# The last 320 edges of a two-layer graph network, laid tile by tile, with three gathers for them in place of eight

## The chip, the cores and the metric

The kernel runs on one core of a Trainium2 chip. The metric is the device time of one execution in microseconds (us), median of the timed runs. The engines are PE (TensorE, matmuls), DVE (VectorE), ACT (ScalarE), POOL (GpSimd) and SP (SyncE, which here only starts DMAs). Each runs its own queue of instructions, and they wait for each other with semaphores.

## The reference

There are 6250 nodes with 256 features and 200000 edges, sorted by their destination `dst`. All is float32.

```
# layer 0
e   = edge_attr @ W_edge + b_edge                  # 200000 x 128 @ 128 x 256
msg = relu(x[src] + e)
agg = segment_sum(msg, dst)                        # sum per destination node
h   = relu(((1 + eps) * x + agg) @ W1 + b1) @ W2 + b2
h   = relu(batchnorm(h))                           # over the nodes
x   = layernorm(x + h)
# layer 1, attention with 4 heads of 64
z   = x @ W                                        # per head
e   = leaky_relu(es[src] + ed[dst])                # es, ed: z times att, per head
e   = where(e == 0, -1000, e)
a   = softmax of e over the edges of one dst
out = layernorm(x + segment_sum(a * z[src], dst))
```

Per edge, a row of a table is fetched by its source: a row of `x` (256 numbers) in layer 0, a row of `z_tab` (256 of z and 4 of es) in layer 1.

## The kernel before, in words

The edges, padded to 200704, are cut into 196 groups of 1024. A group lies on chip as 128 partitions by J = 8 tiles: edge 8 p + j of the group sits on partition p in tile j. The rows of a group are fetched by eight indirect DMAs (gathers) that POOL issues, one for each tile; each fetches one row per partition (`gather`, L405 to L410). The buffers `rows` and `idx` form a ring of RING = 4 slots, u = 0 to 3; group g uses slot g mod 4 in round i = g // 4 of ROUNDS = 49. Each gather adds 16 to the semaphore `rows_in[u]`, so that DVE waits for 16 * 8 * (i + 1) before it reads the rows of round i (L845, L1169).

The last group, number 195, holds only 320 edges. In the order above they sit on 40 partitions, in all eight tiles. POOL's loop has its last round written out (`peeled=1`), so there the group number is a Python integer, and `filled(g)` cuts the eight gathers to 40 partitions. The padding edges have a destination behind the last node.

A window of 128 nodes takes the sum of a group: DVE writes a one-hot matrix of each edge's node, PE multiplies it with the rows (eight tiles, one sum in PSUM), ACT copies the sum, PE turns it and DVE adds it to the accumulator. The kernel has several versions of each layer, chosen by values that it computes. For these inputs it runs the version for one window per group in both layers: `single0_...` in layer 0, and in layer 1 the functions with `fast=True`.

Layer 0, per group: SP loads the indices and the edge attributes; POOL issues four gathers, waits for the edge products of two groups earlier, and issues four more (`single0_gathers`). PE multiplies the edge attributes by `w_edge` (L1022). DVE waits for the rows, adds the bias to them (L1145) and, once PE is through, the edge products (L1150), writes the one-hot matrix (L1156) and adds the turned window of two groups earlier (L1164), for which it first loads the window's place with a `value_load` (L1161). ACT applies the ReLU (L1094). PE sums (L1030) and turns (L1039) one and two groups later. PE starts the edge products of a group when DVE has added those of the group before. POOL may start group g's gathers once group g - 4 is summed.

When all edges of a chunk of 448 nodes are in, the engines finish its nodes between two rounds (L1055, L1063, L1181, L1185). After the last group come the last chunks, the batch norm, the layer norm and the projection to z. POOL clears the accumulator in that time (L1339), behind a wait for layer 0's matmuls.

Layer 1, per group: DVE reduces the destination's scores (L840), adds the turned window of three groups earlier (`finish`: a `value_load` at L881, L867, L868, a drain at L885), waits for the rows (L845), scores the edges (L846 to L854), waits for ACT's exponential, multiplies the rows by it (L953), and writes the two one-hot matrices (L876, L912). PE sums a group one group later (L683). Chunks of nodes are finished between two rounds here too (L586 to L623 on DVE). The engines run their loops with hardware registers; a `value_load` is a load of a number from on-chip memory into such a register.

SP reads `rows_in` too: it reloads the index list of a slot when that slot's gathers are through, and after layer 0 it loads the first four lists of layer 1.

Of the kernel before, what the change touches and what calls it, by code (L numbers as in the profile page):

```python
# [22 lines left out]
ALU = mybir.AluOpType  # L23
# [4 lines left out]
I32 = mybir.dt.int32  # L28
# [11 lines left out]
GROUPS = -(-EDGES // GROUP)  # L40
EPAD = GROUPS * GROUP
RING = 4
ROUNDS = GROUPS // RING
# [27 lines left out]
def build(nc, t):  # L71
    with ExitStack() as ctx:
# [65 lines left out]
        is_early = sb("is_early", [1, 2, CHUNKS + 1])  # L138
        single = sb("single", [1, 1], I32)
        zero_f = sb("zero_f", [P, 1])  # L140
        node_ends = sb("node_ends", [1, 2, CHUNKS + 2], I32)
# [200 lines left out]

        def filled(g):
            return -(-(EDGES - (GROUPS - 1) * GROUP) // J) if isinstance(g, int) and g == GROUPS - 1 else P

# [11 lines left out]
        def pass_loads(sp, L, layer, fast=False):  # L357
# [21 lines left out]
            def body(i, u, g):  # L379
                if layer == 0 and first_round(i):  # L380
                    return
                if not first_round(i):
                    sp.wait_ge(L.rows_in[u], 16 * J * (i + again))
                if not (fast and first_round(i)):
                    sp.dma_start(idx[:, u, :], t["src_idx"][g]).then_inc(L.idx_in[u], 16)
                if layer == 0:
                    sp.wait_ge(L.edge_done, PAIRS * (g - RING + 1))
                    sp.dma_start(edge_in[:, u, :], t["edge_t"][g]).then_inc(L.edge_in[u], 16)
                elif fast:
                    load_ends(i, u, g)  # L390
                else:
                    if not first_round(i):
                        sp.wait_ge(L.group_done, g - RING + 1)
                    sp.dma_start(expo[:, u, :], expo_tab[g]).then_inc(L.edge_in[u], 16)
            rounds(sp, body)
            if layer == 0:
# [8 lines left out]

        def gather(L, table, width, u, count=P, tiles=range(J)):
            for j in tiles:
                nc.gpsimd.indirect_dma_start(  # L408
                    rows[0:count, u, j, 0:width], None, table,
                    bass.IndirectOffsetOnAxis(ap=idx[0:count, u, j:j + 1], axis=0)).then_inc(L.rows_in[u], 16)  # L410

        def pass_gathers(pool, L, layer, begun=False):
            table, width = (t["x"], D) if layer == 0 else (z_tab, ROW)
            again = int(layer == 1 and not begun)

            def body(i, u, g):
                summed = layer == 1 and begun
                if not first_round(i):
                    pool.wait_ge(L.agg_ready if summed else L.group_done, g - RING + 1)
                    pool.sem_inc(passed, 1)  # L420
                pool.wait_ge(L.idx_in[u], 16 * (i + again) + 16)
                if not first_round(i):
                    pool.sem_inc(passed, 1)
                gather(L, table, width, u, filled(g))
            rounds(pool, body, begun=begun, peeled=1)
# [406 lines left out]
        def pass_vector(dve, L, layer, fast=False):  # L832
            window_base = dve.alloc_register(f"window_base{layer}{fast}")

            def score_edges(i, u, g):
# [7 lines left out]
                else:  # L843
                    dve.drain()
                dve.wait_ge(L.rows_in[u], 16 * J * (i + 1))  # L845
                dve.tensor_tensor(js(score[:, 0, :]), js(score[:, 2, :]), rows[:, u, :, D:ROW], ALU.add)  # L846
# [157 lines left out]
        def single0_gathers(pool):  # L1004
            def body(i, u, g):
                pool.wait_ge(layer0.agg_ready, g - RING + 1)
                pool.sem_inc(passed, 1)
                pool.wait_ge(layer0.idx_in[u], 16 * i + 16)
                pool.sem_inc(passed, 1)
                gather(layer0, t["x"], D, u, filled(g), range(J // 2))  # L1010
                pool.wait_ge(edges_done, g - 1)
                pool.sem_inc(passed, 1)
                gather(layer0, t["x"], D, u, filled(g), range(J // 2, J))
            rounds(pool, body, begun=True, peeled=1)
# [124 lines left out]
        def single0_vector(dve):  # L1139
# [28 lines left out]
            def body(i, u, g):  # L1168
                dve.wait_ge(layer0.rows_in[u], 16 * J * (i + 1))  # L1169
                add_bias(u)  # L1170
# [52 lines left out]
        def _(sp):  # L1223
# [20 lines left out]
            with sp.If(one_window < 1):  # L1244
                pass_loads(sp, layer0, 0)
            with sp.Else():
                single0_loads(sp)
# [16 lines left out]
            for u in range(RING):  # L1264
                sp.wait_ge(layer0.rows_in[u], 16 * J * ROUNDS)
                sp.dma_start(idx[:, u, :], t["src_idx"][u]).then_inc(layer1.idx_in[u], 16)
# [17 lines left out]
            with sp.If(bounded < 1):  # L1284
# [7 lines left out]
                with sp.Fori(0, GROUPS // 2) as i:  # L1292
                    for u in range(2):
                        g = i * 2 + u
                        sp.wait_ge(s_rows[u], 2 * 16 * J * i)
                        sp.dma_start(idx[:, u, :], t["src_idx"][g]).then_inc(s_idx[u], 16)
                        sp.dma_start(idx[:, 2 + u, :], t["dst_idx"][g]).then_inc(s_idx[u], 16)
# [208 lines left out]
        def _(dve):  # L1506
# [12 lines left out]
            dve.memset(ln_eps[:, :], LN_EPS)  # L1519
            dve.memset(bn_eps[:, :], BN_EPS)  # L1520
            dve.memset(acc[:, 0, :], 0.0)

# [269 lines left out]
```

## Time and profile before

| | |
|---|---|
| time, median of 3 runs | 4083.08 us (4081.65 to 4084.0) |
| time of the profiled execution | 4083.67 us |
| its span, first to last instruction | 4081.8 us |
| mean granted TensorE clock | 0.875 of full speed |
| PE busy | 2932.1 us (72%), 12812 instructions |
| DVE busy | 2657.0 us (65%), 4473 |
| ACT busy | 737.6 us (18%), 1302 |
| POOL busy | 3022.2 us (74%), 3229 |
| gathers of layer 0 (L408, rows of x) | 1568, the first starts at 2.8 us, the last at 1971.6 |
| gathers of layer 1 (L408, rows of z_tab) | 1568, the first starts at 2077.6 us, the last at 4050.5 |

Times in the rows are in us from the span's start, unless marked ns. A row of a timeline gives the start, the length, engine, line and operation, what it writes from what, how many instructions are merged, and in brackets how long the engine was idle just before and what ended that. "issue" is idle time in which the engine waited for nothing that the profile shows. DVEq and ACTq are the sequencers of DVE and ACT, which carry out register operations, loads into registers and drains. A matmul of 32-bit numbers counts as two, so the eight tiles of a group make x16.

### The profile page before, as it was taken

What the parts mean: (1) busy time and instruction counts of PE and PEld (TensorE: products, weight loads), DVE (VectorE), ACT (ScalarE), POOL (GpSimd) and SP (SyncE); (2) the same over time, 40 slices, a digit from 0 to 9 for tenths busy, and PEclk for the clock granted to TensorE, in tenths of its full rate; (3) what the DMA queues carried; (4) which work ended last, traced back from release to release, by engine and by line L of the source; (5) the groups of instructions that cost most, each with busy time, mean ns of one, the idle gap of its engine ahead of it and who ended that gap; (6) DMA issues with size and microseconds to landing.
All of it is one profiled execution on the core that took longest, in us unless ns stands there. A gap on an engine that the chain in (4) does not pass through costs nothing.

```text
span 4081.8 us, 51066 instructions
## 1 busy us (share of the span) xinstructions
PE 2932.1 (72%) x12812; PEld 2312.8 (57%) x12813; DVE 2657.0 (65%) x4473; ACT 737.6 (18%) x1302; POOL 3022.2 (74%) x3229
## 2 busy tenths in 40 slices
PE   6778778778788888888866666666666666666665
PEld 5666666666666666666644444445444445454544
DVE  6655666656666666666556666666766777677777
ACT  2222222222222222222420000000101111111112
POOL 7777777777777777777467777777777777777775
PEclk9999999999999999999987777877878887777777
DMA  5555555555555555555365555555555555555554
GB/s 183 161 158 156 157 160 162 160 157 160 161 160 167 160 160 155 166 166 165 106 167 158 158 158 157 161 164 159 162 158 162 162 162 166 159 168 163 163 163 119
DMA packets 321268, 650.03 MB, mean 159 GB/s; under 512 B 149824, under 2 KB 170538, under 8 KB 321226
## 3 DMA queue, kind: packets, MB, share of 16 engines
q0 software_dynamic: 150272, 413.00, 35.7%
q1 hardware_dynamic: 164681, 230.37, 18.6%
q10 hardware_dynamic: 6272, 6.19, 0.5%
q8 instruction: 14, 0.23, 0.0%
q14 instruction: 29, 0.23, 0.0%
HBM read 636.22 MB, written 13.08 MB: 159 GB/s over the span
## 4 chain that ended last, share of the span: by engine, by line
POOL 26%; PE 24%; issue 18%; DVE 16%; DMA 7%; ACT 4%; DVEq 3%; ACTq 0%; POOLq 0%; SPq 0%
POOL rows L408 26%; PE psum L1022 12%; DVE rows L1150 7%; PE psum L683 5%; DMA rows<-in_x,idx 3%; DMA rows<-z_tab,idx 3%; DVE rows L1145 3%; PE psum L1030 3%; ACT rows L1094 2%; DVE hot_t L876 2%; DVE rows L953 2%; PE psum L1039 1%; DVE onehot L912 1%; PE psum L1063 1%; PE psum L1055 1%
## 5 line engine op out<-in xcount | busy, mean ns | idle before, releaser
L408 POOL DMA_INDIRECT rows<-z_tab,idx x1568 | 1496.2, 954 | 479.6 <-issue 461.5
L408 POOL DMA_INDIRECT rows<-in_x,idx x1568 | 1490.8, 951 | 479.9 <-issue 435.3
L683 PE MATMUL psum<-rows,onehot 128*128 128x260 f32 x3136 | 1061.9, 511 | 203.7 <-DVE onehot L912 144.0
L683 PEld LDWEIGHTS psum<-rows,onehot 128*128 128x128 f32 x3136 | 805.6, 263 | 401.7 <-issue 221.8
L1022 PE MATMUL psum<-weights,edge_room 128*128 128x256 f32 x3136 | 778.1, 405 | 11.7 <-issue 9.2
L1145 DVE TENSOR_TENSOR rows<-rows,psum 128x2048 f32<-128x2048 f32 x196 | 448.3, 2287 | 504.5 <-DMA rows<-in_x,idx 498.2
L1030 PE MATMUL psum<-rows,onehot 128*128 128x256 f32 x3136 | 708.8, 379 | 0.0
L1022 PEld LDWEIGHTS psum<-weights,edge_room 128*128 128x128 f32 x3136 | 629.6, 206 | 103.2 <-issue 12.1
L1094 ACT ACTIVATE rows<-rows 128x2048 f32<-128x2048 f32 x196 | 374.4, 1910 | 1480.1 <-DVE rows L1150 1480.1
L1030 PEld LDWEIGHTS psum<-rows,onehot 128*128 128x128 f32 x3136 | 595.8, 190 | 81.0
L1150 DVE TENSOR_TENSOR rows<-rows,psum 128x2048 f32<-128x2048 f32 x196 | 448.3, 2287 | 229.1 <-PE psum L1022 215.2
L953 DVE TENSOR_TENSOR rows<-rows,psum 128x1024 f32<-128x1024 f32 x392 | 461.1, 1217 | 76.5 <-ACT psum L801 76.5
L665 PE MATMUL psum<-ed_win,hot_t 128*128 128x12 bf16 x1576 | 70.9, 170 | 440.9 <-DVE hot_t L876 440.8
L1039 PE MATMUL psum<-ident,agg_sb 128*128 128x128 f32 x392 | 89.9, 313 | 353.8 <-ACT agg_sb L1098 314.9
L798 ACT ACTIVATE rows<-expo 128x32 f32<-128x32 f32 x196 | 44.9, 229 | 1636.2 <-DVE expo L854 1636.2
L665 PEld LDWEIGHTS psum<-ed_win,hot_t 128*128 128x128 bf16 x1576 | 54.0, 98 | 495.3 <-issue 252.2
L846 DVE TENSOR_TENSOR score<-score,rows 128x32 f32<-128x32 f32 x196 | 37.9, 193 | 414.9 <-DMA rows<-z_tab,idx 406.7
L1039 PEld LDWEIGHTS psum<-ident,agg_sb 128*128 128x128 f32 x392 | 40.7, 145 | 436.3 <-ACT agg_sb L1098 205.6
L876 DVE TENSOR_SCALAR hot_t<-dst_t,node_at 128x256 bf16<-128x256 int32 x788 | 239.3, 366 | 0.1
L1156 DVE TENSOR_TENSOR onehot<-dst_off,psum 128x1024 f32<-128x1024 f32 x196 | 238.0, 1214 | 0.0
L912 DVE TENSOR_TENSOR onehot<-dst_off,psum 128x1024 f32<-128x1024 f32 x196 | 237.0, 1209 | 0.0
L693 PE MATMUL psum<-ident,agg_sb 128*128 128x128 f32 x392 | 77.9, 280 | 85.9 <-ACT agg_sb L773 84.2
(145 smaller groups left out, 1560.7 us busy)
## 6 DMA issues: line engine op xcount, KB each, us to landing
dst_t<-in_dst_jp SPq DMA_DIRECT2D x197, 512.0 KB
edge_room<-in_edge_t SPq DMA_DIRECT2D x196, 512.0 KB, 3.9
rows<-in_x,idx POOLq DMA_INDIRECT x1568, 2.9
rows<-z_tab,idx POOLq DMA_INDIRECT x1568
z_tab<-edge_room SPq DMA_DIRECT2D x14, 455.0 KB, 5.8
idx<-in_src_idx SPq DMA_DIRECT2D x392, 4.0 KB, 1.6
dst_t<-in_x_t SPq DMA_DIRECT2D x14, 448.0 KB, 5.6
rows<-in_x_t SPq DMA_DIRECT2D x14, 448.0 KB, 6.0
```

The costliest lines, as they stand in the source:

```text
L408: nc.gpsimd.indirect_dma_start(rows[0:count, u, j, 0:width], None, table, bass.IndirectOffsetOnAxis(ap=idx[0:count, u, j:j + 1], axis=0)). ...
L683: last = pe.matmul(banks[4 + u % 2][0:WIN, 0:width], onehot[:, u % 2, j, :], rows[:, u, j, 0:width], start=(j == 0), stop=(j == J - 1))
L876: last = dve.tensor_scalar(hot_t[:, part], dst_t[:, u % 2, part], node_at[:, bass.ds(g, 1)], None, ALU.is_equal)
L912: dve.tensor_tensor(onehot[:, hot, :, :], off.unsqueeze(2).to_broadcast([P, J, WIN]), iota_ps.unsqueeze(1).to_broadcast([P, J, WIN]), ALU. ...
L953: dve.tensor_tensor(z, z, w.unsqueeze(3).to_broadcast([P, J // 2, HEADS, HEAD_D]), ALU.mult).then_inc(L.msg_ready, 1)
L1022: last = pe.matmul(banks[j // 2][:, (j % 2) * D:(j % 2 + 1) * D], edge_in[:, u, j * P:(j + 1) * P], w_edge[:, :], start=True, stop=True)
L1030: last = pe.matmul(banks[4 + u % 2][:, 0:D], onehot[:, u % 2, j, :], rows[:, u, j, 0:D], start=(j == 0), stop=(j == J - 1))
L1039: last = pe.transpose(banks[6 + u % 2][:, k * WIN:(k + 1) * WIN], agg_sb[:, k * P:(k + 1) * P], ident[:, :])
L1094: act.activation(rows[:, u, :, 0:D], rows[:, u, :, 0:D], ACT.Relu).then_inc(layer0.msg_ready, 1)
L1145: dve.tensor_tensor(all_rows, all_rows, bias_turn[(u + 1) % 2].unsqueeze(1).to_broadcast([P, J, D]), ALU.add)
L1150: dve.tensor_tensor(all_rows, all_rows, psum[:, 0:PAIRS, :].rearrange("p b (j d) -> p (b j) d", j=2), ALU.add).then_inc(added, 1)
L1156: dve.tensor_tensor(onehot[:, u % 2, 0:n, :], here.unsqueeze(2).to_broadcast([P, n, WIN]), iota_sum[u % 2].unsqueeze(1).to_broadcast([P, n ...
```

## The change

The last group is laid tile by tile: its edge 128 j + p sits on partition p in tile j, so that 320 edges fill tiles 0 and 1 and half of tile 2. The arrays that follow the edges' places (`src_idx`, `dst_pm`, `dst_jp`, `edge_t`) are put in that order on the host for the last group; a copy of the old order, `src_seq`, serves one version that does not run here. Three gathers of all 128 partitions fetch the group, in both layers, and in layer 0 the wait between the first four and the last four gathers of that group is gone.

With three gathers the semaphore of slot 3 ends at 16 * 5 less than 16 * 8 * 49. So the waits for slot 3 change: DVE's wait takes its value in all rounds but the first from a new row of 49 numbers, `rows_due`, which DVE computes at the start; it is loaded with a `value_load` just before the wait (`rows_here`). For the other three slots the wait is what it was. SP's count after layer 0 is a constant and is lowered by the same amount. The other hunks belong to versions that do not run with these inputs (the loop of `pass_loads` without `fast`, `src_seq`, the wait behind `pass_loads(sp, layer0, 0)`).

```diff
 EPAD = GROUPS * GROUP
+LAST_TILES = -(-(EDGES - (GROUPS - 1) * GROUP) // P)
 RING = 4
...
         single = sb("single", [1, 1], I32)
+        rows_due = sb("rows_due", [1, ROUNDS], I32)
         zero_f = sb("zero_f", [P, 1])
...
-        def filled(g):
-            return -(-(EDGES - (GROUPS - 1) * GROUP) // J) if isinstance(g, int) and g == GROUPS - 1 else P
+        def is_last(g):
+            return isinstance(g, int) and g == GROUPS - 1
...
                         sp.wait_ge(L.group_done, g - RING + 1)
-                    sp.dma_start(expo[:, u, :], expo_tab[g]).then_inc(L.edge_in[u], 16)
-            rounds(sp, body)
+                    of = expo_tab[g]
+                    if is_last(g):
+                        of = of.rearrange("p c -> (p c)").rearrange("(j p h) -> p j h", p=P, h=HEADS)
+                        sp.dma_start(expo[:, u, :].rearrange("p (j h) -> p j h", j=J), of).then_inc(L.edge_in[u], 16)
+                    else:
+                        sp.dma_start(expo[:, u, :], of).then_inc(L.edge_in[u], 16)
+            rounds(sp, body, peeled=int(layer == 1 and not fast))
             if layer == 0:
...
-        def gather(L, table, width, u, count=P, tiles=range(J)):
+        def gather(L, table, width, u, tiles=range(J)):
             for j in tiles:
                 nc.gpsimd.indirect_dma_start(
-                    rows[0:count, u, j, 0:width], None, table,
-                    bass.IndirectOffsetOnAxis(ap=idx[0:count, u, j:j + 1], axis=0)).then_inc(L.rows_in[u], 16)
+                    rows[:, u, j, 0:width], None, table,
+                    bass.IndirectOffsetOnAxis(ap=idx[:, u, j:j + 1], axis=0)).then_inc(L.rows_in[u], 16)
+
+        def gather_all(L, table, width, u, g):
+
+            gather(L, table, width, u, range(LAST_TILES if is_last(g) else J))
+
+        def rows_here(dve, L, i, u):
+
+            if u == RING - 1 and not first_round(i):
+                due = dve.value_load(rows_due[0:1, bass.ds(i, 1)], min_val=16 * J, max_val=16 * J * ROUNDS)
+                dve.wait_ge(L.rows_in[u], due)
+            else:
+                dve.wait_ge(L.rows_in[u], 16 * J * (i + 1))
...
                     pool.sem_inc(passed, 1)
-                gather(L, table, width, u, filled(g))
+                if layer == 1 and begun:
+                    gather_all(L, table, width, u, g)
+                else:
+                    gather(L, table, width, u)
             rounds(pool, body, begun=begun, peeled=1)
...
                     dve.drain()
-                dve.wait_ge(L.rows_in[u], 16 * J * (i + 1))
+                rows_here(dve, L, i, u)
                 dve.tensor_tensor(js(score[:, 0, :]), js(score[:, 2, :]), rows[:, u, :, D:ROW], ALU.add)
...
                 pool.sem_inc(passed, 1)
-                gather(layer0, t["x"], D, u, filled(g), range(J // 2))
+                if is_last(g):
+                    gather_all(layer0, t["x"], D, u, g)
+                    return
+                gather(layer0, t["x"], D, u, range(J // 2))
                 pool.wait_ge(edges_done, g - 1)
                 pool.sem_inc(passed, 1)
-                gather(layer0, t["x"], D, u, filled(g), range(J // 2, J))
+                gather(layer0, t["x"], D, u, range(J // 2, J))
             rounds(pool, body, begun=True, peeled=1)
...
             def body(i, u, g):
-                dve.wait_ge(layer0.rows_in[u], 16 * J * (i + 1))
+                rows_here(dve, layer0, i, u)
                 add_bias(u)
...
                 pass_loads(sp, layer0, 0)
+                sp.wait_ge(layer0.rows_in[RING - 1], 16 * J * ROUNDS)
             with sp.Else():
...
             for u in range(RING):
-                sp.wait_ge(layer0.rows_in[u], 16 * J * ROUNDS)
+                sp.wait_ge(layer0.rows_in[u], 16 * (J * ROUNDS - (J - LAST_TILES) * (u == RING - 1)))
                 sp.dma_start(idx[:, u, :], t["src_idx"][u]).then_inc(layer1.idx_in[u], 16)
...
                         sp.wait_ge(s_rows[u], 2 * 16 * J * i)
-                        sp.dma_start(idx[:, u, :], t["src_idx"][g]).then_inc(s_idx[u], 16)
+                        sp.dma_start(idx[:, u, :], t["src_seq"][g]).then_inc(s_idx[u], 16)
                         sp.dma_start(idx[:, 2 + u, :], t["dst_idx"][g]).then_inc(s_idx[u], 16)
...
             dve.memset(bn_eps[:, :], BN_EPS)
+            dve.tensor_scalar(rows_due[:, :], iota_i[0:1, 0:ROUNDS], float(16 * J), float(16 * J), ALU.mult, ALU.add)
+            dve.drain()
+            dve.tensor_scalar(rows_due[:, ROUNDS - 1:], rows_due[:, ROUNDS - 1:], float(16 * (J - LAST_TILES)), None,
+                              ALU.subtract)
             dve.memset(acc[:, 0, :], 0.0)
...
     edge_p = np.concatenate([edge, np.zeros((pad, EDGE_D), edge.dtype)])
+
+
+    def tiled(a):
+        last = a[EPAD - GROUP:].reshape((J, P) + a.shape[1:]).swapaxes(0, 1).reshape((GROUP,) + a.shape[1:])
+        return np.concatenate([a[:EPAD - GROUP], last])
+    src_q, dst_q, edge_q = (tiled(a) for a in (src_p, dst_p, edge_p))
     x_t = np.zeros((D, NPAD), x.dtype)
...
         "x": x,
-        "src_idx": src_p.reshape(GROUPS, P, J),
+        "src_idx": src_q.reshape(GROUPS, P, J),
+        "src_seq": src_p.reshape(GROUPS, P, J),
         "dst_idx": dst_p.reshape(GROUPS, P, J),
-        "dst_pm": dst_p.reshape(GROUPS, P, J).transpose(1, 0, 2).reshape(P, GROUPS * J),
+        "dst_pm": dst_q.reshape(GROUPS, P, J).transpose(1, 0, 2).reshape(P, GROUPS * J),
         "dst_ext": np.concatenate([end, dst_p, end]).reshape(1, EPAD + 2),
-        "dst_jp": np.concatenate([dst_p, np.full(GROUP, NODES, np.int32)]).reshape(GROUPS + 1, P, J)
+        "dst_jp": np.concatenate([dst_q, np.full(GROUP, NODES, np.int32)]).reshape(GROUPS + 1, P, J)
                     .transpose(0, 2, 1).reshape(GROUPS + 1, 1, GROUP),
...
         "last": dst_p[GROUP - 1::GROUP].reshape(1, GROUPS),
-        "edge_t": edge_p.reshape(GROUPS, P, J, EDGE_D).transpose(0, 3, 2, 1).reshape(GROUPS, EDGE_D, GROUP),
+        "edge_t": edge_q.reshape(GROUPS, P, J, EDGE_D).transpose(0, 3, 2, 1).reshape(GROUPS, EDGE_D, GROUP),
         "x_t": by_half(x_t),
```

## Rows read from the trace of the kernel before

**Rows 1.** which engine waited for whom: total us, times, longest us

```profile
POOL rows L408 <- issue: 896.8, 2943, 0.3
...
POOL rows L408 <- PE psum L1030: 25.9, 80, 1.9
...
POOL rows L408 <- PE psum L683: 15.9, 52, 0.3
...
DVE rows L1145 <- DMA rows<-in_x,idx: 498.2, 163, 3.9
DVE score L846 <- DMA rows<-z_tab,idx: 406.7, 139, 3.9
...
DVE score L840 <- issue: 27.6, 13, 2.2
```

**Rows 2.** timeline of POOL, end of layer 0

```profile
1961.87 0.95 POOL L408 DMA_INDIRECT rows<-in_x,idx  x1 [0.30 <-issue]
1963.12 0.92 POOL L408 DMA_INDIRECT rows<-in_x,idx  x1 [0.30 <-issue]
...
1971.63 0.92 POOL L408 DMA_INDIRECT rows<-in_x,idx  x1 [0.30 <-issue]
```

**Rows 3.** timeline of DVE, last group of layer 0

```profile
1971.95 0.42 DVE L1164 TENSOR_TENSOR acc<-acc,psum 128x256 f32 x1
1974.17 2.29 DVE L1145 TENSOR_TENSOR rows<-rows,psum 128x2048 f32<-128x2048 f32 x1 [1.80 <-DMA rows<-in_x,idx]
1977.09 2.29 DVE L1150 TENSOR_TENSOR rows<-rows,psum 128x2048 f32<-128x2048 f32 x1 [0.64 <-PE psum L1022]
```

**Rows 4.** chain that ended last (start, length, what), last group of layer 0

```profile
1973.60 3.47 PE psum L1022 x16
```

**Rows 5.** timeline of POOL, last gather of layer 1

```profile
4050.51 0.92 POOL L408 DMA_INDIRECT rows<-z_tab,idx  x1 [0.30 <-issue]
```

**Rows 6.** timeline of DVE, layer 1: groups 187, 191 and 195

```profile
3974.92 0.19 DVE L846 TENSOR_TENSOR score<-score,rows 128x32 f32<-128x32 f32 x1 [3.44 <-DMA rows<-z_tab,idx]
...
4017.62 0.19 DVE L846 TENSOR_TENSOR score<-score,rows 128x32 f32<-128x32 f32 x1
...
4057.02 0.27 DVE L868 TENSOR_TENSOR edge_room<-edge_room,psum 4x128 f32 x1
4057.41 0.19 DVE L846 TENSOR_TENSOR score<-score,rows 128x32 f32<-128x32 f32 x1
```

**Rows 7.** line L881 on DVE's sequencer (ns min/median/max, first and last start)

```profile
L881 DVEq FUSED_REGOPS  x388: 46/190/190, 2116.1 to 4069.2; - x194
L881 DVEq TENSOR_LOAD <-plan x196: 299/305/319, 2115.8 to 4068.9; - x196
L881 DVEq SEQ_ASSERT  x196: 23/23/33, 2116.3 to 4069.5; - x196
```

**Rows 8.** chain that ended last, layer 1: groups 187 and 194

```profile
3970.20 4.69 DMA rows<-z_tab,idx
...
4048.48 0.30 DVEq L881
4048.82 0.19 DVEq L881
```

**Rows 9.** line L313 on ACT's sequencer

```profile
L313 ACTq TENSOR_LOAD <-node_ends x54: 273/286/1428, 63.3 to 4035.5; - x54
```

**Rows 10.** timeline of DVE, start of the kernel

```profile
16.61 0.26 DVE L1536 CAST first_f<-node_x 128x196 f32<-128x196 int32 x1 [4.29 <-DMA node_x<-in_dst_pm]
```

**Rows 11.** timelines of PE and POOL, layer 1 around 4001 us

```profile
4001.49 6.70 PE L683 MATMUL psum<-rows,onehot 128*128 128x260 f32 x16 [0.77 <-DVE onehot L912]
...
4011.76 0.95 POOL L408 DMA_INDIRECT rows<-z_tab,idx  x1 [0.30 <-issue]
```

**Rows 12.** busy us by window: PE, PEld, DVE, ACT, POOL, clock, DMA share, GB/s

```profile
4042.85:4049.94 7.09, 5.82 (x29) 4.55 (x29) 6.35 (x16) 0.62 (x3) 5.26 (x7) 0.85 0.43 130
4049.94:4057.41 7.47, 4.86 (x30) 3.92 (x29) 6.35 (x17) 0.62 (x3) 1.19 (x2) 1.00 0.21 59
```


## The prediction

> **What bounds the kernel now.** I read the list of waits first, then the timelines of POOL and DVE around the ends of the two layers, then the chain that ended last. The list of waits [rows 1] names the pacemaker. POOL issues 3136 gathers, and before 2943 of them it waited for nothing but its own 0.3 us between two instructions; its waits for PE in layer 1 are no longer than that 0.3, and the longest in layer 0 is a single 1.9. DVE is the engine that waits for POOL: 498.2 us over 163 groups in layer 0 and 406.7 over 139 in layer 1, some 3 us a group, longest 3.9. So through the bulk of each layer the gathers set the time, and the reader would expect five gathers fewer at each end to be time won.
>
> That reading holds only where the end of a layer still hangs on the gathers, so the second look is at the two ends.
>
> Layer 0: the last group's eight gathers (40 rows each) start at 1963.12 to 1971.63 [rows 2], that is 8.51/7 = 1.22 us apart, against 1963.12 - 1961.87 = 1.25 for a full one. DVE's first use of the rows is L1145 at 1974.17, after 1.80 us of waiting for them [rows 3]. But the next operation, L1150, starts at 1977.09 after a wait of 0.64 for PE: it adds PE's edge products to the rows. The chain of waits goes through those products (1973.60, 3.47 long), not through L1145 [rows 4]. The gathers left the chain before the last group.
>
> Layer 1: the last gather starts at 4050.51 [rows 5]. The last group that waited for rows is number 187, at 3974.92 (3.44 us). The rows of group 191 (4017.62) and of the last, 195 (4057.41), were there when DVE came: no wait stands beside them [rows 6]. The nodes of a chunk are finished between groups 187 and 188 and between 191 and 192, DVE falls behind there and is still behind at the end: 4057.41 - 4050.51 = 6.9 us after the last gather's start, where the chain shows 4.69 for group 187, which did wait [rows 8].
>
> **The change part by part.**
>
> *Gathers.* Eight of 40 rows become three of 128; POOL's last round is written out, so the count of three does take hold. POOL saves 8 x 1.22 - 3 x 1.25 = 6.0 us at the end of each layer, 12 us in all if both were waited for. Layer 1: none was waited for, 0. Layer 0: the three start at 1963.12, 1964.37 and 1965.62; the rows were in use 1974.17 - 1971.63 = 2.54 after the last start before, and even with twice that they are there by 1970.7. L1145 then begins when DVE is free, after L1164 (1971.95 + 0.42 = 1972.37). It ends with 2.29 at about 1975.3, and L1150 still stands until PE's products end at 1977.07. Gain 0; PE is late next, by 1.7 us. PE's products wait for the additions of the group before, not for rows, so they don't move either. The dropped wait for the edge products ahead of the second half of the gathers frees POOL alone, which has nothing behind it but a clearing of the accumulator that waits for layer 0's matmuls. SP's four reloads of the index lists behind the changed count stand behind loads of x that wait for the same matmuls.
>
> *Reading the due count.* In the ring's last slot (u = 3), rounds 1 to 48 of both layers, DVE now loads its wait value from memory: 96 loads. The nearest rows are the load of `plan` in `finish` [rows 7]: 0.305 for the load, 0.19 for the register operation behind it, 0.023 for the assertion, together 0.52. The chain near the end [rows 8] shows the start of such a load at 4048.48 and the end of the operation behind it at 4048.82 + 0.19 = 4049.01: 0.53, so with the assertion I take 0.56, gaps included. For the upper bound the dearest load of any kind in the trace is ScalarE's slowest, 1.43 [rows 9], so 1.43 + 0.21 = 1.6; the lower bound is 0, where something hides it.
>
> The Trainium skill (Perfetto Trace Analysis, Sequencer-only Instruction) says that of what the sequencer handles alone the profile reports execution only, and the wait before and the propagation after stay outside: by that the 0.52 is a floor. The chain agrees, 0.34 from one start to the next where the load itself lasts 0.30; two loads cost 1.04 by the bare durations and 1.12 by the chain.
>
> What covers a load: in most rounds the wait for rows that stands right behind it (about 3 us, [rows 1]). In the last group of layer 0 the 0.56 brings L1145 to about 1973.0, still 1.6 us inside PE's cover. In layer 1 the load stands behind `finish`'s drain, so it can't run beside the work ahead of it: 4057.02 + 0.27 to 4057.41 leaves 0.12 us there now. Behind group 187 no wait for rows is left, so the loads of groups 191 and 195 are bare: 2 x 0.56 = 1.1 us. What is queued behind them on DVE is the whole scoring, one-hot and node work of the group, and ACT and PE wait for that; nothing from group 188 to the end waits for POOL.
>
> Earlier bare loads (groups in the stretches behind a finished chunk) are given back, as POOL does not notice: it waited 0.3 at most.
>
> *The rest.* Two small operations and a drain ahead of DVE's first clearing: a 128x32 operation took 0.19 [rows 6], so about 0.5 us, hidden in DVE's 4.29 us wait for the destination list [rows 10]; 0.5 is the price without that cover. The other order of the last 1024 edges changes neither counts nor shapes of PE's, DVE's and ACT's work. Longer loop code: DVE stood up to 2.2 us without a wait at the first operation after a chunk, 13 times [rows 1]; I take 0 and keep one such pause, 2.2 us, for the range.
>
> *Sum.* -0 - 0 + 1.1 + 0 = +1.1 us. The profiled execution took 4083.67 us (its span 4081.8 and 1.9 around it); the median of the three timed runs is 4083.08, 0.6 below. Forecast from the median: 4083.1 + 1.1 = 4084.2 us.
>
> **Rivals.**
>
> *Both ends hang on the gathers*: -12 + 1.1, 4072.2 us. For it speaks POOL's unbroken issue over both layers; against it the missing waits in layer 1 and L1150's wait in layer 0. Chance 0.05.
>
> *L1145's wait was worth its length in layer 0*: it starts 1974.17 - 1973.0 = 1.2 us earlier and the end follows: 4083.1 - 1.2 + 1.1 = 4083.0. Against it: PE's products would have to move as well. Chance 0.09.
>
> *DVE's lag is not given back* (the slower side): every bare load reaches the end. 196 - 139 = 57 groups of layer 1 and 196 - 163 = 33 of layer 0 have no wait for rows; by the timeline 13 and 5 of them are u = 3 groups with a load: 18 x 0.56 = 10.1, 4093.2 us. It decides where POOL's reserve falls below the lag. The thinnest reserve in layer 1 that I found is the first gather of group 192: it needs the sum of group 188, done at 4001.49 + 6.70 = 4008.19, and starts at 4011.76 [rows 11], 3.6 us later; a load uses 0.56 of that. Chance 0.05.
>
> *DVE runs freer once POOL is silent*: the last 5.7 us of layer 1's gathers go away beside DVE's work. Group 193 to 194 took 7.09 us with POOL busy 5.26 of them, 194 to 195 took 7.47 with POOL busy 1.19, and DVE's busy time is 6.35 in both [rows 12]. At most the idle 0.7 us of one group could be won, 4083.5; the trace says 0. The Trainium skill (SBUF — State Buffer, Who interferes with whom) has GpSimd and some VectorE operations lock each other out of a shared port; this trace shows no sign of it. Chance 0.03.
>
> **How the numbers follow.** Forecast 0.72; the rest, code placement and clock, 0.06, half of it within 0.2%. A measurement of this kernel can tell about 0.2%, 8.2 us, from no change. Faster by more than that: the first rival and a little of the rest, 0.06. Slower: the third and a little of the rest, 0.07. Same: 0.87. The range goes down to the second rival without the loads, 4083.1 - 1.2 = 4081.9, less the runs' own scatter of 1.4 below their median, 4080.5; up to both loads at their bound and one more pause, 4083.1 + 3.3 + 2.2 = 4088.6. The two rivals outside are left out.
>
> **What would show it.** The profile after has L1145's last wait for rows gone and L1150's wait for PE longer by some 1.2, ending where it ended. POOL's last gather of each layer starts 6 us earlier against its last full group. A load stands before L846 in groups 191 and 195, and these start 0.5 to 0.6 and then 1.1 us later against group 190. It is wrong if the accumulator's clearing on POOL after layer 0 comes earlier, if DVE shows a wait for rows in groups 188 to 195, or if POOL waits for a layer 1 sum by more than 0.3.

## The result: 0.5% slower, and not where the change was made

The changed kernel took 4101.5 us in the median of 4 runs (4100.32 to 4102.3), the kernel before 4083.31 beside it (4 runs): ratio 1.0048, interval 1.0036 to 1.006. The forecast was 4084.2 us with a range up to 4088.6; the measured time lies above both. The profiled execution took 4100.32 us with a span of 4098.1, against 4083.67 and 4081.8 before: 16.65 us more. The mean granted TensorE clock was 0.869 (before 0.875).

Lines have moved: L408 is L415 now, L846 is L868, L1022 is L1047, L1145 is L1170, L1150 is L1175, and the new load is L426.

The gathers as the page groups them (busy us, mean ns of one | idle before), first of the kernel before:

```profile
L408 POOL DMA_INDIRECT rows<-z_tab,idx x1568 | 1496.2, 954 | 479.6 <-issue 461.5
L408 POOL DMA_INDIRECT rows<-in_x,idx x1568 | 1490.8, 951 | 479.9 <-issue 435.3
```

and of the changed one:

```profile
L415 POOL DMA_INDIRECT rows<-in_x,idx x1563 | 1501.4, 961 | 478.2 <-issue 430.1
L415 POOL DMA_INDIRECT rows<-z_tab,idx x1563 | 1496.8, 958 | 477.8 <-issue 460.9
```

Five gathers fewer per layer, and yet more busy time: a single gather takes 10 ns longer in layer 0 and 4 ns longer in layer 1. The idle time between them is as before. 1563 x 10 ns is 15.6 us, 1563 x 4 ns another 6.3, and POOL sets the pace through most of both layers.

DVE's first use of the rows shows that the loss comes evenly. Timeline of DVE, groups 36, 74 and 113 of layer 0, before:

```profile
378.07 2.29 DVE L1145 TENSOR_TENSOR rows<-rows,psum 128x2048 f32<-128x2048 f32 x1 [3.66 <-DMA rows<-in_x,idx]
...
758.67 2.29 DVE L1145 TENSOR_TENSOR rows<-rows,psum 128x2048 f32<-128x2048 f32 x1 [3.78 <-DMA rows<-in_x,idx]
...
1150.21 2.29 DVE L1145 TENSOR_TENSOR rows<-rows,psum 128x2048 f32<-128x2048 f32 x1 [3.85 <-DMA rows<-in_x,idx]
```

and after, with the last group's two additions, which answer to [rows 3]:

```profile
381.16 2.29 DVE L1170 TENSOR_TENSOR rows<-rows,psum 128x2048 f32<-128x2048 f32 x1 [3.69 <-DMA rows<-in_x,idx]
...
764.87 2.29 DVE L1170 TENSOR_TENSOR rows<-rows,psum 128x2048 f32<-128x2048 f32 x1 [3.96 <-DMA rows<-in_x,idx]
...
1159.25 2.29 DVE L1170 TENSOR_TENSOR rows<-rows,psum 128x2048 f32<-128x2048 f32 x1 [2.44 <-DMA rows<-in_x,idx]
...
1989.54 2.29 DVE L1170 TENSOR_TENSOR rows<-rows,psum 128x2048 f32<-128x2048 f32 x1 [0.82 <-issue]
...
1993.44 2.29 DVE L1175 TENSOR_TENSOR rows<-rows,psum 128x2048 f32<-128x2048 f32 x1 [1.61 <-PE psum L1047]
```

The shift is 3.09, 6.20, 9.04 and, in the last group, 15.37 us. Such a straight line is no event: a small cost repeats. Layer 1 begins 13.56 us late (its first gather starts at 2091.11, before at 2077.55), and some 3 us more come in layer 1, whose gathers are 4 ns longer. The stretch between the layers, from the last group's second addition to that gather, took 97.67 us after 100.46; as it is 97.33 in e3_loads_only and 99.14 in h2_extra_40, which lose nothing, this part of the difference is not put down to the change. The list of waits shows DVE's side:

```profile
POOL rows L415 <- issue: 891.0, 2925, 0.3
...
DVE rows L1170 <- DMA rows<-in_x,idx: 530.9, 167, 4.2
...
DVE score L868 <- DMA rows<-z_tab,idx: 398.9, 134, 4.3
```

Against [rows 1], DVE waited 32.7 us longer for rows in layer 0; 18.1 of that it had spent before on the wait for PE's products behind it (215.2 at L1150, now 197.1). In layer 1 it waited 7.8 us less for rows, and e3_loads_only, which has the loads alone, waits as little (391.7). POOL waited for nothing but its own 0.3 ahead of 2925 of its 3126 gathers, much as before.

### The profile page after: what moved, and what is told of

Same layout as the page of the kernel before. It is cut to its first block, busy times and chain, and to the rows that moved or that the text cites. A ratio compares the mean times of both kernels' runs of the same rounds, so it can differ in the third digit from the quotient of the medians.

```text
span 4098.1 us, 51442 instructions
## 1 busy us (share of the span) xinstructions
PE 2937.5 (72%) x12812; PEld 2321.3 (57%) x12813; DVE 2655.2 (65%) x4475; ACT 738.4 (18%) x1302; POOL 3035.0 (74%) x3219
## 4 chain that ended last, share of the span: by engine, by line
POOL 26%; PE 22%; issue 19%; DVE 17%; DMA 8%; DVEq 4%; ACT 3%; POOLq 0%; SPq 0%; ACTq 0%
POOL rows L415 26%; PE psum L1047 11%; DVE rows L1175 6%; PE psum L705 4%; DMA rows<-in_x,idx 4%; DVE rows L1170 3%; DMA rows<-z_tab,idx 3%; DVE hot_t L898 2%; PE psum L1055 2%; DVE rows L975 2%; ACT rows L1119 2%; PE psum L1064 1%; DVE onehot L934 1%; PE psum L1080 1%; PE psum L1088 1%
## 5 line engine op out<-in xcount | busy, mean ns | idle before, releaser
L415 POOL DMA_INDIRECT rows<-in_x,idx x1563 | 1501.4, 961 | 478.2 <-issue 430.1
L415 POOL DMA_INDIRECT rows<-z_tab,idx x1563 | 1496.8, 958 | 477.8 <-issue 460.9
L705 PE MATMUL psum<-rows,onehot 128*128 128x260 f32 x3136 | 1070.6, 515 | 202.8 <-DVE onehot L934 145.4
L705 PEld LDWEIGHTS psum<-rows,onehot 128*128 128x128 f32 x3136 | 810.3, 265 | 405.0 <-issue 221.0
L1170 DVE TENSOR_TENSOR rows<-rows,psum 128x2048 f32<-128x2048 f32 x196 | 448.4, 2288 | 537.4 <-DMA rows<-in_x,idx 530.9
L1047 PE MATMUL psum<-weights,edge_room 128*128 128x256 f32 x3136 | 776.9, 405 | 11.7 <-issue 9.2
L1047 PEld LDWEIGHTS psum<-weights,edge_room 128*128 128x128 f32 x3136 | 628.6, 206 | 102.9 <-issue 12.1
L1175 DVE TENSOR_TENSOR rows<-rows,psum 128x2048 f32<-128x2048 f32 x196 | 448.4, 2288 | 212.3 <-PE psum L1047 197.1
L868 DVE TENSOR_TENSOR score<-score,rows 128x32 f32<-128x32 f32 x196 | 38.1, 194 | 417.1 <-DMA rows<-z_tab,idx 398.9
```

Source lines behind the costliest of these rows:

```text
L415: nc.gpsimd.indirect_dma_start(rows[:, u, j, 0:width], None, table, bass.IndirectOffsetOnAxis(ap=idx[:, u, j:j + 1], axis=0)).then_inc(L.r ...
L705: last = pe.matmul(banks[4 + u % 2][0:WIN, 0:width], onehot[:, u % 2, j, :], rows[:, u, j, 0:width], start=(j == 0), stop=(j == J - 1))
L1047: last = pe.matmul(banks[j // 2][:, (j % 2) * D:(j % 2 + 1) * D], edge_in[:, u, j * P:(j + 1) * P], w_edge[:, :], start=True, stop=True)
L1170: dve.tensor_tensor(all_rows, all_rows, bias_turn[(u + 1) % 2].unsqueeze(1).to_broadcast([P, J, D]), ALU.add)
L1175: dve.tensor_tensor(all_rows, all_rows, psum[:, 0:PAIRS, :].rearrange("p b (j d) -> p (b j) d", j=2), ALU.add).then_inc(added, 1)
```

## The experiments

In every run two things are read: the ratio to the kernel before on the same chip, and the mean length of a gather in the page's two groups ("960/958" is layer 0/layer 1). The kernel before has 951/954, the changed one 961/958. The texts of what was expected go by medians instead: 946 and 953 in the kernel before, 957 in both layers of the changed one.

### Which part of the change does it?

**e1_no_copy**: the changed kernel without the new array `src_seq`, which only a version that doesn't run reads.

```diff
-                        sp.dma_start(idx[:, u, :], t["src_seq"][g]).then_inc(s_idx[u], 16)
+                        sp.dma_start(idx[:, u, :], t["src_idx"][g]).then_inc(s_idx[u], 16)
...
-        "src_seq": src_p.reshape(GROUPS, P, J),
```

> The changed kernel without the array src_seq (the host's copy of the old order, read only by a version that does not run). Theory place: the extra array moves the tables of rows in memory and so lengthens every gather; then the gathers are back at 946 ns (layer 0) and 953 ns (layer 1) as before, and the time is 4083.3 + two bare loads of 0.7 = 4084.7 us. Theory loads (the reads of the due count on DVE disturb POOL) and theory program (POOL's shorter program): 957 ns in both layers, 4101.5 us.

Measured: 1.0046 (1.003 to 1.0063), 960/958. Still slow.

**e2_copy_only**: the kernel before with that array, the same two lines the other way round.

> The kernel before with the array src_seq added and nothing else. Theory place: 957 ns a gather in both layers, so some 15 us more in layer 0 and 5 to 6 in layer 1, 4103 us. Theories loads and program: 946 and 953 ns, 4083.3 us.

Measured: 0.9996 (0.9987 to 1.0006), 950/954. The extra array is not the cause, neither taken away nor added.

**e3_loads_only**: the kernel before with `rows_due` and DVE's loads of it (`rows_here`), all values as without them.

> The kernel before with the 96 loads of the due count on DVE and nothing else of the change (eight gathers of 40 rows, full counts). Theory loads: 957 ns a gather, 4103 us. Theories place and program: 946 and 953 ns, and 4083.3 + 2 x 0.7 = 4084.7 us, because only the loads of groups 191 and 195 of layer 1 are bare.

Measured: 1.0 (0.999 to 1.0009), 951/954. The loads are not it.

**e4_no_loads**: the changed kernel, DVE's last round written out and its wait a constant, so that nothing is loaded.

```diff
...
-            if u == RING - 1 and not first_round(i):
-                due = dve.value_load(rows_due[0:1, bass.ds(i, 1)], min_val=16 * J, max_val=16 * J * ROUNDS)
-                dve.wait_ge(L.rows_in[u], due)
-            else:
-                dve.wait_ge(L.rows_in[u], 16 * J * (i + 1))
+            missing = (J - LAST_TILES) * (isinstance(i, int) and i == ROUNDS - 1 and u == RING - 1)
+            dve.wait_ge(L.rows_in[u], 16 * J * (i + 1) - 16 * missing)
...
```

> The changed kernel without any load of a due count: DVE's last round of each layer is written out, so that the wait for the last group takes a constant. Theory loads: 946 and 953 ns a gather, 4083 us. Theories place and program: 957 ns, and 4101.5 - 1.4 = 4100 us.

Measured: 1.004 (1.0026 to 1.0055), 961/958. What is left of the change is the order of the last group and its gathers.

**f3_full_before**: the kernel before, old order and eight gathers, only the cut to 40 rows removed.

```diff
-            return -(-(EDGES - (GROUPS - 1) * GROUP) // J) if isinstance(g, int) and g == GROUPS - 1 else P
+            return P
```

> The kernel before in its old order, with the eight gathers of the last group over all 128 partitions, in every version. Theory partial: 957 ns in both layers, some 20 us more, 4101 us. Theories length and order: 946 and 953 ns, 4082 us, as the ends of the layers do not wait for the gathers.

Measured: 1.0057 (1.004 to 1.0073), 963/960:

```profile
L408 POOL DMA_INDIRECT rows<-in_x,idx x1568 | 1509.9, 963 | 478.8 <-issue 433.0
L408 POOL DMA_INDIRECT rows<-z_tab,idx x1568 | 1505.3, 960 | 479.6 <-issue 464.3
```

This one line makes the whole loss, without anything else of the change. The number of instructions in the program is the same as before. So the 16 gathers of 40 rows had made the other 3120 shorter.

**f2_same_length**: the changed kernel with five `sem_inc` of POOL behind the three gathers of each layer, one for each gather that is gone.

> The changed kernel with five empty instructions on POOL behind the three gathers of each layer's last group, so that POOL's program is as long as before. Theory length: 946 and 953 ns, 4083.5 us. Theories partial and order: 957 ns in both layers, 4100 us.

Measured: 1.0045 (1.0029 to 1.0062), 963/960. The length of POOL's program is not it.

**f1_partial_elsewhere**: the changed kernel with gathers of 40 rows only in the versions of the layers that don't run.

```diff
...
-                    gather(L, table, width, u)
+                    gather(L, table, width, u, count=lambda j: 40 if is_last(g) else P)
```

> The changed kernel, where only a version of layers 0 and 1 that does not run gets gathers of 40 rows again (for its last group). Theory partial (a program that holds a gather of fewer than 128 rows anywhere issues all its gathers in the shorter time): 946 ns in layer 0 and 953 in layer 1, and 4082.1 + 1.4 = 4083.5 us. Theories length (five POOL instructions fewer) and order (the tiled order of the data): 957 ns, 4100 us.

Measured: 1.0049 (1.0032 to 1.0066), 960/958. Short gathers that stand in the program and don't run do nothing here; all of them stand ahead of the last gather that runs.

**f4_third_of_64**: the changed kernel with the third gather of the last group cut to its 64 edges.

> The changed kernel with its third gather cut to the 64 rows that are left. Theory partial: 946 and 953 ns, 4083.5 us. Theories length and order: 957 ns, 4100 us.

Measured: 1.0049 (1.0032 to 1.0065), 963/961. Running a cut gather is not enough either.

### Which layer's last group, and how many rows?

**g1_cut_layer0** and **g2_cut_layer1**: the kernel before with its cut in one layer alone.

```diff
-                gather(L, table, width, u, filled(g))
+                gather(L, table, width, u)
```

```diff
-                gather(layer0, t["x"], D, u, filled(g), range(J // 2))
+                gather(layer0, t["x"], D, u, P, range(J // 2))
...
-                gather(layer0, t["x"], D, u, filled(g), range(J // 2, J))
+                gather(layer0, t["x"], D, u, P, range(J // 2, J))
```

> The kernel before, with the 40-row cut of the last group's eight gathers kept in layer 0 only; layer 1's last group gathers all 128 partitions. So far every program that ran 40-row gathers in both layers had a gather of 946 ns (layer 0) and 953 ns (layer 1) in the median, every other one 957 to 960. Theory A (something stays behind from the last short gathers, also into the next execution): one set per execution is enough, both layers are at 946 to 953, ratio within 0.2% of 1. Theory B (each layer's own end counts, the short gathers of a layer shorten that layer): layer 0 at 946, layer 1 at 957 to 960, some 4 to 6 us longer, ratio 1.001 to 1.0015. Theory C (it is the last gathers of an execution that stay behind for the next one): layer 0 at 957 to 960, layer 1 at 946 to 953, ratio 1.003 to 1.004.

> The kernel before, with the 40-row cut in layer 1 only; layer 0's last group gathers all 128 partitions. Theory A (one set per execution is enough): both layers at 946 to 953 ns, ratio within 0.2% of 1. Theory B (each layer's own end): layer 0 at 957 to 960, layer 1 at 946 to 953, ratio 1.003 to 1.004. Theory C (the last gathers of an execution stay behind for the next): layer 0 at 946 and, as nothing disturbs it between, layer 1 as well at 946 to 957, ratio 1.0 to 1.001.

Measured: cut in layer 0 alone 1.0051 (1.0034 to 1.0068):

```profile
L408 POOL DMA_INDIRECT rows<-in_x,idx x1568 | 1506.0, 960 | 483.7 <-issue 433.3
L408 POOL DMA_INDIRECT rows<-z_tab,idx x1568 | 1501.7, 958 | 479.4 <-issue 461.6
```

Cut in layer 1 alone 0.9997 (0.9988 to 1.0007):

```profile
L408 POOL DMA_INDIRECT rows<-z_tab,idx x1568 | 1496.5, 954 | 479.6 <-issue 463.9
L408 POOL DMA_INDIRECT rows<-in_x,idx x1568 | 1489.9, 950 | 480.6 <-issue 433.9
```

The end of layer 1 decides for both layers, for gathers that ran up to 4 ms before it. The two runs fetch the same number of rows in all, so the sum of the rows is not what counts. Of the theories on record A falls with the first run, B with layer 0 of both; C named the right place but still forecast short gathers for layer 1 in the first run, and these stayed long.

**g3_48_rows**: the kernel before, the eight gathers cut to 48 rows.

> The kernel before with its last group's gathers cut at 48 partitions in place of 40 (the same eight instructions, 8 rows more each; the added rows belong to no edge and are not used). Theory D (what counts is that 40 is no whole multiple of 16, the number of DMA engines): 957 to 960 ns in both layers, ratio 1.004 to 1.006. Rival (any eight short gathers do it, the 64-row one of the run before was only too few): 946 to 953 ns, ratio within 0.2% of 1.

Measured: 1.0004 (0.9994 to 1.0013), 950/954. Theory D (no whole multiple of 16) falls.

**g4_third_of_72**: e4_no_loads with the third gather cut to 72 rows.

```diff
...
-            gather(L, table, width, u, range(LAST_TILES if is_last(g) else J))
+            count = lambda j: 72 if is_last(g) and j == LAST_TILES - 1 else P
+            gather(L, table, width, u, range(LAST_TILES if is_last(g) else J), count)
...
```

> Three gathers per last group, the wait counts constant (no loads, as in the run without loads), and the third gather cut to 72 rows, which leaves 8 over a multiple of 16, as 40 does; layout and order as in the changed kernel. Theory D (no whole multiple of 16): gathers at 946 to 953 ns as in the kernel before, ratio 0.998 to 1.0. Rival (a certain number of short gathers, or of rows, is wanted): 957 to 960 ns, ratio 1.004 to 1.005.

Measured: 0.9997 (0.9988 to 1.0007), 950/954:

```profile
L417 POOL DMA_INDIRECT rows<-z_tab,idx x1563 | 1491.5, 954 | 478.4 <-issue 459.7
L417 POOL DMA_INDIRECT rows<-in_x,idx x1563 | 1485.3, 950 | 481.1 <-issue 433.8
```

One short gather per layer is enough, with the new order of edges.

### Has it to be the last one?

**h1_first_of_eight**: the kernel before, one single gather of 40 rows: the first of layer 1's last eight.

> The kernel before; of its 16 last-group gathers only one is cut to 40 rows, the first of the eight of layer 1; the seven behind it and all of layer 0 gather 128 partitions. Theory A (the very last gather of an execution decides, and leaves something for the next execution): 957 to 960 ns in both layers, ratio 1.004 to 1.006. Theory B (any short gather in layer 1's last group does it): 946 and 953 ns, ratio within 0.2% of 1.

Measured: 1.005 (1.0033 to 1.0067), 961/957. With seven full gathers behind it, it changes nothing.

**h2_extra_40** and **h3_extra_128**: the changed kernel as it is, and one more gather behind its last.

```diff
...
                 pass_gathers(pool, layer1, 1, begun=True)
+                nc.gpsimd.indirect_dma_start(
+                    node_x[0:40, 0, 0:ROW], None, z_tab,
+                    bass.IndirectOffsetOnAxis(ap=idx[0:40, RING - 1, 0:1], axis=0)).then_inc(extra_in, 16)
+                pool.wait_ge(extra_in, 16)
```

> The changed kernel as it is, with one more gather of 40 rows on POOL behind its last one, into a part of the node features that nobody reads any more, and a wait of POOL for it. Theory A (the last gather of an execution decides): the added gather makes all others short, 946 and 953 ns, ratio 0.999 to 1.002. Theory B (a short gather among the group's own is wanted) and the theory that the whole program's layout counts: 957 to 960 ns, ratio 1.004 to 1.006.

> The same added gather behind the last one, of 128 rows. All theories but one: 957 to 960 ns, ratio 1.004 to 1.006, as the changed kernel. If it comes out at 946 and 953, it is the added instruction or the wait behind it that counts, not its length.

Measured: with 40 rows 1.0002 (0.9992 to 1.0011). POOL's end in its timeline, and then the page's groups:

```profile
4043.28 0.96 POOL L416 DMA_INDIRECT rows<-z_tab,idx  x1 [0.30 <-issue]
4044.55 0.93 POOL L1411 DMA_INDIRECT node_x<-z_tab,idx  x1 [0.30 <-issue]
```

```profile
L416 POOL DMA_INDIRECT rows<-z_tab,idx x1563 | 1491.7, 954 | 478.0 <-issue 461.7
L416 POOL DMA_INDIRECT rows<-in_x,idx x1563 | 1485.5, 950 | 479.5 <-issue 432.6
```

With 128 rows 1.0041 (1.0027 to 1.0055), the same two views:

```profile
4066.70 0.96 POOL L416 DMA_INDIRECT rows<-z_tab,idx  x1 [0.30 <-issue]
4067.96 0.97 POOL L1411 DMA_INDIRECT node_x<-z_tab,idx  x1 [0.30 <-issue]
```

```profile
L416 POOL DMA_INDIRECT rows<-in_x,idx x1563 | 1502.4, 961 | 478.0 <-issue 431.9
L416 POOL DMA_INDIRECT rows<-z_tab,idx x1563 | 1497.9, 958 | 477.7 <-issue 463.0
```

The two programs differ in one number of one instruction, whose result nobody reads and behind which POOL only waits for it. The 3126 gathers ahead of it differ by 11 and 4 ns in the mean, and its own length (0.93 and 0.97) is no part of that. The difference is there from the start: the gathers between 4 and 44 us have a median of 946 ns in the one and 957 in the other, as over the whole of layer 0. This is the whole effect, isolated.

**h4_short_first**: the changed kernel with the extra gather of 40 rows ahead of all others.

> The changed kernel with one more gather of 40 rows ahead of its first one (into a part of the node features that is written later), and a wait of POOL for it, some 2 to 4 us at the start. Theory A (the last gather of an execution decides): no help, 957 to 960 ns, ratio 1.004 to 1.007. Rival (a short gather shortens those that run behind it): 946 ns at least in layer 0, ratio 1.0 to 1.003.

Measured: 1.0047 (1.0031 to 1.0064), 962/958, though the next gather starts at 7.05 us instead of 2.79. A short gather does nothing for those that follow it in the same execution.

### Which lengths, and is there more to win?

**i2_extra_96**: h2_extra_40 with 96 rows.

> The changed kernel with one more gather of 96 rows behind its last one. If a whole multiple of 64 rows in the last gather keeps the long times: 946 and 953 ns, ratio 0.999 to 1.002. If a whole multiple of 32 keeps them: 957 to 960 ns, ratio 1.004 to 1.006.

Measured: 1.0 (0.999 to 1.0009), 951/954. As the last gather of an execution, 40, 48, 72 and 96 rows gave the short times, 64 and 128 the long ones. That fits the first case of what was expected here, a whole multiple of 64 rows, as does the 24 of the next run; why it should be 64 no run shows.

**i1_last_of_24**: e4_no_loads with an extra last gather of 24 rows.

> Three full gathers per last group, wait counts constant (no loads), and behind the last gather of layer 1 one more of 24 rows into a part of the node features that nobody reads any more. The last gather of an execution decides, and 24 is no whole multiple of 32 or 64: gathers of 946 and 953 ns, and the loads' 1 to 2 us gone, ratio 0.998 to 1.0. Rival (the shorter the last gather, the shorter all others): under 944 ns in layer 0, ratio below 0.998. Rival (a last gather must have more rows than 32): 957 to 960 ns, ratio 1.003 to 1.005.

Measured: 4079.83 us against 4082.95, 0.9995 (0.9986 to 1.0004), 951/954. A shorter one brings no more, and the best form of the change can't be told from the kernel before.

## Why the prediction was wrong

**The step that failed** is the first of the sum: "Eight of 40 rows become three of 128" was priced as 6.0 us of POOL's time at each end, with gain 0, and the 3120 other gathers kept their length without a line on it. By the page they cost 961 - 951 = 10 ns more in layer 0 and 4 in layer 1. The loss comes with f3_full_before, which only makes the last gathers full (1.0057), and is taken back by h2_extra_40, which leaves all of the change in place and adds a short gather behind it. The reading ahead of it, that "through the bulk of each layer the gathers set the time", was right, and is why 10 ns on each reach the end.

How a last gather can act on those ahead of it is not settled. f1, g1, h1 and h4 show that a short gather anywhere else, in a version that doesn't run or earlier in the execution, has no effect. Two explanations are left. An execution may leave something behind for the next one: no run changed its last gather from one execution to the next, and none shows a program's very first execution by itself. Or the program itself may fix the length before it starts, by the last gather that stands in it: in every run the gather that ran last is also the last one in POOL's program, so nothing tells the two apart. Nor is it shown why 96 rows count as 40 and 64 as 128. And the last gather isn't all: among the long ones, the median of layer 0 is 957 ns in most runs but 960 in f2, f3 and f4, and f2 differs from the changed kernel by a few `sem_inc` alone. The Trainium skill (Perfetto Trace Analysis, DMA Instruction — SWDGE (GPSIMD)) says that such a DMA's end in the profile is the moment its last descriptor is written, and the movement of data isn't in it. By that the 10 ns lie in the time up to the last descriptor; the trace agrees so far as the idle 0.30 us between two gathers stayed as it was, and no run shows which step of a gather they are in.

**No gain at the ends: held.** In layer 0's last group the wait for rows is gone (0.82 <-issue above, for 1.80 of [rows 3]) and the wait for PE grew from 0.64 to 1.61, by 0.97 where some 1.2 was forecast. The last gather now starts 9.04 us ahead of L1170 (1980.50, 1989.54) where it was 2.54, and nothing comes earlier for it: POOL's clearing of the accumulator waits for PE as before, and came 16.35 us later (2009.01, before 1992.66), as much as L1175 in that group (1993.44, before 1977.09). In layer 1 no wait for rows stands at groups 188 to 195, POOL's last gather starts at 4062.77, and POOL waits for a sum of layer 1 by 0.3 at most (L705, 48 times), as before. So none of the signs of being wrong that the prediction named came up, and it was wrong all the same. One of its sums is off, without consequence: 1972.37 + 2.29 is 1974.7, not 1975.3, which is the end with the load already in it.

**The loads: right in place, off in size.** Timeline of DVE after, groups 190, 191, 194 and 195, which answers to [rows 6, 12]:

```profile
4026.34 0.19 DVE L868 TENSOR_TENSOR score<-score,rows 128x32 f32<-128x32 f32 x1
4034.27 0.19 DVE L868 TENSOR_TENSOR score<-score,rows 128x32 f32<-128x32 f32 x1 [0.81 <-issue]
...
4066.36 0.19 DVE L868 TENSOR_TENSOR score<-score,rows 128x32 f32<-128x32 f32 x1
...
4072.72 0.42 DVE L889 TENSOR_TENSOR acc<-acc,psum 128x256 f32 x1
...
4074.15 0.19 DVE L868 TENSOR_TENSOR score<-score,rows 128x32 f32<-128x32 f32 x1 [0.82 <-issue]
```

The gap ahead of a bare one grew from 0.12 to 0.82, so 0.70 for 0.56 forecast. The load's parts on DVE's sequencer:

```profile
L426 DVEq ALU_OP  x96: 40/40/45, 89.2 to 4073.4; - x96
L426 DVEq TENSOR_LOAD <-rows_due x96: 299/305/321, 89.3 to 4073.5; - x96
L426 DVEq FUSED_REGOPS  x96: 190/190/190, 89.6 to 4073.9; - x96
L426 DVEq SEQ_ASSERT  x96: 23/23/23, 89.9 to 4074.1; - x96
```

They add up to 0.558; the rest is between them. The operation of 40 ns ahead of the load is a part that the prediction left out: the row of `plan` has one too ([rows 7], 388 FUSED_REGOPS to 196 loads, the shorter ones from 46 ns). The Trainium skill (Perfetto Trace Analysis, Sequencer-only Instruction) says that the profile reports only the execution of such an instruction; the 0.70 against 0.558 agrees with that.

On the path the first of the two loads cost 0.60 (group 190 shifted by 16.05, from 4010.29, group 191 by 16.65). The second opened the same gap, but a pause of DVE in that group was gone, which had stood ahead of L867 (now L889) before:

```profile
4056.68 0.42 DVE L867 TENSOR_TENSOR acc<-acc,psum 128x256 f32 x1 [0.38 <-issue]
```

So the step from 194 to 195 grew only by 0.32 (7.79 for 7.47); in e3_loads_only, with the old order, it is 7.78 as well. Against group 190, group 191 started 0.60 later, as forecast, but group 195 only 0.69 and not 1.1. In sum: h2_extra_40, the change without the longer gathers, stands at 1.0002 (0.9992 to 1.0011), and the forecast was 1.0003; with an interval of some 4 us to either side this can't tell 1.1 us from nothing.

**The rivals.** None named the cause. DVE's lag isn't the loss: e4_no_loads has no load and loses 0.4%. That DVE runs freer behind a silent POOL does not show where only the gathers differ: 7.79 from 194 to 195 in the changed kernel with three, 7.78 in e3_loads_only with eight. In e4_no_loads the step is 6.99, with neither load nor pause, for 7.47 before; it has three gathers and DVE's last round written out, and no run separates these two. This rival and both on the gathers' ends would have made it faster. What the prediction called "the rest, code placement and clock" was given 0.06 and 0.07 for slower in all, with 4093.2 as the dearest case: the chances were far too sharp for a kernel in which one engine issues 3136 equal instructions back to back.

## What to carry to other kernels

Where an engine issues thousands of equal instructions without a gap, their own length is a term of the sum, even if the change touches only the last of them: 10 ns on each was worth more than any wait that the prediction weighed. After a change compare the mean length of the pacing instruction before anything else, and plot a shift over time: a straight line means a cost per instruction, a step means an event. And leave room in the range for such a term, as nothing in the trace of before showed it.

## What the hardware showed that was not expected

The length of nearly every gather in this program depends on how many rows the gather fetches that runs last (in all runs also the last one in POOL's program). With 24, 40, 48, 72 or 96 rows there, all full gathers take 950 to 951 ns in layer 0 and 954 in layer 1 in the mean; with 64 or 128 rows 960 to 963 and 957 to 961. It is worth 0.4 to 0.6% of the time, it was the same on every chip on which kernels of both kinds ran, and one useless gather of 40 rows behind all others (0.93 us) buys it back. A last gather of 128 rows does not explain all of a length: the long gathers' medians, 957 ns in most runs, are 960 in three.
